# Starting the second feed-forward layer 50 chunk ticks, instead of 64, behind the first

### What is the reference?

```python
def act_quant(x):      # per token
    scale = 127.0 / clip(max(abs(x), axis=-1), 1e-05)
    return clip(round(x * scale), -128, 127) / scale
def weight_quant(w):   # ternary, one scale for the matrix
    scale = 1.0 / clip(mean(abs(w)), 1e-05)
    return clip(round(w * scale), -1, 1) / scale
def bit_linear(x, w):
    return einsum('bsd,hd->bsh', act_quant(x), weight_quant(w))

def attn(x):           # 9 shifted copies of v, gated
    v = einsum('bld,ed->ble', x, value_W)
    gates = sigmoid(x @ gate_W.T)                 # 9 x 1024 columns
    out = sum over 9 shifts of roll(v, -s) * gate_s
    return layernorm(out) * gamma + beta

def ffn(x):
    h = bit_linear(x, w1)                         # 1024 -> 4096
    h = silu(depthwise_conv1d(h, conv_w, conv_b)) # 3 taps along the tokens
    return bit_linear(h, w2)                      # 4096 -> 1024

x = x + layernorm(attn(layernorm(x)))
x = x + layernorm(ffn(layernorm(x)))
```

### What does the change do?

The distance between the layers, LAG, is counted in ticks instead of periods: the second layer of period p takes the ticks 32p + 50 to 32p + 81, and the whole feed-forward part has 402 ticks (FT) instead of 416. The ticks of the first layer, of the maximum and of the quantization stay where they are; statistics, eviction, add and store of the finished tiles move with the second layer (y_done). No instruction is added or dropped.

```diff
-LAG = 2
+LAG = 50
 W1T = HC * NP
-FT = HC * (NP + LAG)
+FT = HC * NP + LAG
 TAIL = 12
 
 
 def y_done(p, tt):
 
-    return HC * (p + LAG) + (HC * tt + HC - 1) // NTT[p]
+    return HC * p + LAG + (HC * tt + HC - 1) // NTT[p]
...
-                p, hc = divmod(f, HC)
-                p -= LAG
+                p, hc = divmod(f - LAG, HC)
                 if p >= 0:
                     for s in range(hc * NTT[p], (hc + 1) * NTT[p]):
                         tt, kc = divmod(s, HC)
...
                         if tt == 0 and kc % 4 == 0:
                             E.wait_ge(s_qc, 8 * p + kc // 4 + 1)
```

### Where does the old version spend its time?

One profiled execution on the slowest core, in us unless ns is written; L12 is line 12 of the kernel. 1 busy time (PEld: TensorE's weight loads), 2 busy tenths in 40 slices (PEclk: granted clock), 3 DMA queues, 4 the chain that ended last, 5 costly groups with the idle time before them and its releaser, 6 DMA issues.

```text
span 2244.0 us, 34727 instructions; the slowest of 8 cores (2199.2 to 2244.0 us)
## 1 busy us (share of the span) xinstructions
PE 2056.6 (92%) x10280; PEld 993.6 (44%) x10386; DVE 1590.5 (71%) x2326; ACT 1070.5 (48%) x1525; POOL 523.6 (23%) x855
## 2 busy tenths in 40 slices
PE   1998997899998999999999666999999999999998
PEld 0443443344443444444444322455555555555553
DVE  3236653387753698848995789788788788788782
ACT  0222323576755566556663675444444444444430
POOL 1000000265412465115651243101101101100111
PEclk9999998999999999999999998999999999999999
DMA  9898999999999799999986421111211111211112
GB/s 198 231 215 239 237 234 178 328 323 322 329 264 316 247 295 303 297 290 315 315 304 219 132 85 48 44 53 39 53 53 38 54 53 38 53 49 38 39 57 75
DMA packets 183844, 392.78 MB, mean 175 GB/s; under 512 B 82566, under 2 KB 91094, under 8 KB 177000
## 3 DMA queue, kind: packets, MB, share of 16 engines
q1 hardware_dynamic: 147736, 278.29, 42.1%
q10 hardware_dynamic: 34048, 91.27, 11.2%
q0 software_dynamic: 1872, 20.97, 6.0%
HBM read 308.03 MB, written 86.02 MB: 176 GB/s over the span
## 4 chain that ended last, share of the span: by engine, by line
PE 64%; DMA 14%; DVE 6%; issue 6%; SPq 4%; ACT 3%; POOL 1%; ACTq 0%; DVEq 0%; POOLq 0%
PE ps L1010 26%; PE ps L1063 18%; PE ps L1025 16%; DMA wf<-w_prep 4%; SPq L356 3%; DMA gate_t<-gw_dram 3%; DMA vr<-v_dram 2%; PE ps L996 2%; DMA x1T<-pr 1%; DMA v_dram<-gr 1%; DVE cv L646 1%; DMA gate_t<-gate_prep 1%; ACT gr L843 1%; DMA x1T<-x_dram 1%; ACT cv L870 1%
## 5 line engine op out<-in xcount | busy, mean ns | idle before, releaser
L1010 PE MATMUL ps<-gate_t,x1T 128*128 128x512 bf16 x4513 | 1000.5, 381 | 31.4 <-DMA gate_t<-gw_dram 16.8
L1010 PEld LDWEIGHTS ps<-gate_t,x1T 128*128 128x128 bf16 x4608 | 451.5, 98 | 578.0 <-issue 43.9
L1025 PE MATMUL ps<-k3w,m_t 128*128 128x386 bf16 (+1 forms) x2816 | 516.0, 328 | 63.5 <-DVE cv L646 62.9
L1063 PE MATMUL ps<-m_t,hs 128*128 128x512 fp8e4 x2048 | 489.3, 379 | 0.0
L843 ACT ACTIVATE gr<-ps 128x1024 bf16<-128x1024 f32 x288 | 290.6, 1016 | 361.5 <-PE ps L1010 296.4
L870 ACT ACTIVATE cv<-ps,cw_s 128x384 f32<-128x384 f32 (+1 forms) x352 | 200.4, 569 | 437.5 <-PE ps L1025 437.5
L1025 PEld LDWEIGHTS ps<-k3w,m_t 128*128 128x128 fp8e4 x2816 | 273.5, 99 | 295.2 <-issue 108.5
L620 DVE TENSOR_TENSOR pr<-gr,vr 128x1024 bf16<-128x1024 bf16 x256 | 175.8, 687 | 221.2 <-ACT gr L843 181.0
L625 DVE SCALAR_TENSOR_TENSOR cv<-ps,cw_s,cv 128x384 f32<-128x384 f32 (+1 forms) x352 | 210.5, 598 | 148.8 <-ACT cv L870 147.6
L1063 PEld LDWEIGHTS ps<-m_t,hs 128*128 128x128 bf16 x2048 | 200.0, 98 | 205.5
L640 DVE TENSOR_TENSOR acc<-acc,pr 128x1024 f32<-128x1024 f32 x224 | 272.5, 1217 | 0.0
(11 more groups left out here) (101 smaller groups left out, 1459.2 us busy)
## 6 DMA issues: line engine op xcount, KB each, us to landing
vr<-v_dram SPq DMA_DIRECT2D x288, 256.0 KB, 9.7
wf<-w_prep SPq DMA_DIRECT2D x128, 512.0 KB, 10.6
gate_t<-gw_dram SPq DMA_DIRECT2D x27, 2048.0 KB, 13.0
gate_t<-gate_prep POOLq DMA_DIRECT2D x9, 2048.0 KB, 19.6
gw_dram<-gate_t ACTq DMA_DIRECT2D x9, 2048.0 KB, 16.1
xt<-x_tm SPq DMA_DIRECT2D x32, 512.0 KB, 9.7
x_dram<-acc ACTq DMA_DIRECT2D x32, 512.0 KB, 8.0
xt<-x_dram SPq DMA_DIRECT2D x32, 512.0 KB, 3.7
```

Of the source, the lines that this page charges most:

```text
L1010: mm = E.matmul(ps[:, u + h, :], x1T[:, t % 9, kc, :], gate_t[:, unit % 2, kc, 512 * h:512 * h + 512], start=(kc == 0), stop=(kc == DC - 1))
L1025: mm = E.matmul(ps[:, 4 + f % 3, 0:w], m1_t[:, hc, 128 * kc:128 * kc + 128], k3w[p % 2][:, kc, 0:w], start=(kc == 0), stop=(kc == DC - 1))
L1063: mm = E.matmul(ps[:, u + h, :], hs[p % 3][:, kc, 128 * tt:128 * tt + 128], m2_t[:, kc, 512 * h:512 * h + 512], start=(kc == 0), stop=(kc ...
```

### What were the times without the change?

| | |
|---|---|
| time, median of three runs | 2229.07 us (lowest 2227.94) |
| profiled execution's own time | 2245.52 us |
| its span on the slowest core (core 2) | 2244.0 us |
| spans of the eight cores | 2199.2 to 2244.0 us |
| mean granted TensorE clock of the cores | 0.98 to 0.993 of full speed |
| busy share: TensorE (PE) / VectorE (DVE) / ScalarE (ACT) | 92% / 71% / 48% |
| idle time of PE just before the first layer's matmuls (L1025) | 63.5 us, of it 62.9 us ended by the third tap on DVE (L646) |

### What did the forecast say?

TensorE was taken to bound the kernel where both layers run (busy 92.55 of 93 us), VectorE the first period's quantization ahead of that. The terms 39 + 6 - 18 = +27 us gave 2256 us, between 2238 and 2280.

### Faster or slower?

The kernel now needs 1.5% more time.

The changed kernel took 2264.71 us (median of six runs) and the kernel before 2233.6 us in the same number of runs: a ratio of 1.0146, 95% interval 1.0123 to 1.017. The ratio leaves out two executions of each kernel that ran in a slower state of the chip (2325 to 2549 us); the means of the other four are 2263.7 and 2231.1 us, so the change costs about 33 us. The profiled execution took 2261.1 us, and the slowest core (core 7) has a span of 2259.5 us.

The account below looks back on a forecast made before the run.

Parts of the forecast that it names:

- The gain at the end: End of the part, second layer alone: 14 ticks of 1.30 us move forward, so the end comes 18 us earlier.
- The wait: Second to tenth period: the second layer waits for the last piece's cast, about 4.3 us each, +39 us for nine.
- TensorE doesn't win the wait back: Rest of each later period: TensorE is full, so the stall of about 4.3 us is not recovered.
- The reason behind the size: Last cast, tick 59: VectorE trails TensorE by up to three ticks; stall 3.3 + 1.2 - 0.3, about 4.3 us.
- the 1.2 us: Each later period's quantization: tile ends shift, so one more residual add of 1.22 us falls among it.
- the 0.3 us: Each later period: the wait that the new stall replaces, taken off the stall as 0.3 us.
- The front: First period's quantization, from its last cast on: some 5 ticks paced by TensorE's 2.6 us instead of VectorE, +6 us.
- Clock dips: Behind the stalls: a lower granted clock could add time, no size given; the half-idle stretch was granted 0.83 only.
- The rival of the prediction: Later periods: stalls only take up existing slack, the end comes 18 us earlier, 2211 us; no separate chance given.

### Why was the prediction right?

The prediction said 2256 us, between 2238 and 2280, and slower than before; measured were 2264.71 us.

The main cause of the measured loss is a new wait of TensorE, the engine that bounds this part, for the last casts of each period's quantization on VectorE. At a distance of 50 ticks TensorE waits three times in each period, 0.23 + 0.60 + 2.64 us, restarts after each (0.16 us), and the period takes 89.12 us instead of 85.16. With the distance at 52, and nothing else altered, TensorE waits for no cast, the period is 85.59 us, and the kernel is slightly faster than before (ratio 0.9973, interval 0.9949 to 0.9997).

- **The gain at the end: right.** The prediction took 14 ticks of the second layer at 1.30 us, 18 us, from the end. The stretch behind the last period's broadcast became 18.4 us shorter (66.00 to 47.64).
- **The wait: right in place and nearly in size.** The prediction read from the old timeline when the last cast is written (1743.2) and when the second layer would want it (1739.9), and came to 4.3 us a period, 39 us for nine (its terms, 3.3 + 1.2 - 0.3, add up to 4.2, which makes 38). Measured are 3.96 us a period, and with the slow ticks below 34.8 + 5.5 = 40.3 us for the nine.
- **TensorE doesn't win the wait back: right.** VectorE had slack later in the period (it idled 3.31 us directly after the last cast), but TensorE had none: nearly all of its other instructions follow each other at the distance of before.
- **The reason behind the size: half right.** The prediction laid the late cast to VectorE's backlog, added 1.2 us for a residual add that moves into the quantization, and took off 0.3 us for a wait for a third tap that the new one would replace. That wait is still there (0.28 us, at another tick). With the add put behind the last cast, the last wait was 2.62 us instead of 2.64. With half of the quantization left out the two smaller waits went, and the last stayed at 2.43 us. What the prediction missed is a second limit: the last cast stands in VectorE's program behind the second tap of the first-layer chunk of the same tick (59), and TensorE makes that chunk directly before it wants the cast. The way through ScalarE's tap (0.58 us), two taps, a mask and the cast was 2.7 us long even with half of the quantization left out, when VectorE stood idle ahead of it. With the quantization placed ahead of the taps the wait fell to 1.60 us, and with half of the quantization as well it was gone (period 84.49 us). In the changed kernel both limits lie within 0.13 us of each other, which is why a sum from the backlog alone came out nearly right. That the size came out is luck in part: the 1.2 us had no effect of its own, the 0.3 us was not saved, and the restarts (three of 0.16 us) were not in the sum.
- **The front: mis-sized, and for another reason.** The prediction put +6 us on the first period's quantization, where the second layer's ticks were to fill idle time of TensorE; its reason was that some ticks there would be paced by TensorE instead of VectorE, and it counted no wait for a cast in this period. Measured are +10.3 us, from the first broadcast to the second. At a distance of 52, where TensorE waits for no cast, the same stretch took 90.1 to 91.1 us on the eight cores against 88.5 to 89.5 before, +1.6 us; so most of the rest goes with the waits. At 50 TensorE waits twice (2.53 and 4.00 us) and then runs at the lower clock for some matmuls: eight of the first layer took 2.69 us behind the first of these waits and 2.55 us behind the second, against 1.47 us elsewhere.
- **Clock dips: named as a risk, and there.** In two of the eight whole periods the first ticks behind the last wait ran slower, and the period took 90.80 us instead of 89.12. On the slowest core of the changed kernel, TensorE's timeline behind one of these waits:

```profile
1570.57 1.02 PE L1062 MATMUL ps<-m_t,hs 128*128 128x512 fp8e4 x4 [2.64 <-DVE hs L777]
1571.43 2.42 PE L1025 MATMUL ps<-k3w,m_t 128*128 128x386 bf16 x8
1573.64 2.23 PE L1062 MATMUL ps<-m_t,hs 128*128 128x512 fp8e4 x6
1575.71 1.47 PE L1025 MATMUL ps<-k3w,m_t 128*128 128x386 bf16 x8
```

  The windows give the granted clock of the same stretch (seventh figure after the window, in parts of full speed), once behind the wait without slow ticks and once behind this one:

```profile
1480.80:1486.00 5.20, 4.55 (x25) 2.47 (x26) 1.89 (x5) 1.09 (x2) 0.00 (x0) 1.00 0.01 2
...
1570.50:1576.00 5.50, 5.43 (x20) 2.45 (x21) 1.32 (x3) 1.09 (x2) 0.00 (x0) 0.69 0.00 0
```

  The mean of 0.69 is a mixture of the full clock (2.4 GHz) and half of it (1.2 GHz). The slow ticks cost 1.69 us each time they come; that is how a wait of a few us cost more than its own length here.
- **The rival of the prediction**, that the waits only take up slack and the time falls to 2211 us, did not come about at a distance of 50. At 52 something near it did (2221.21 us).

VectorE takes its instructions strictly in the order of its program: with half of the quantization it stood idle for 0.70 us ahead of a tap while the values for the cast behind that tap were ready. The Trainium skill says the same in "PSUM — Partial Sum Buffer", section "Engine vs sequencer instructions": the queues of ScalarE, VectorE and GpSimd are strict FIFO. The trace agrees.

What stays open: why slow ticks follow some of the waits and not others of the same length, and what the new order of VectorE's program is worth at a distance of 64 or 52, which was not run.

### What carries over to other kernels?

Before two stages are brought closer together, find for the last piece of the hand-over where it stands in the producer's program, what stands ahead of it there, and what of that hangs on something which the consumer itself issues just before it waits. Such a round trip can stay when the producer gets less to do: here half of the quantization left 2.43 us of the last wait of 2.64 us. Compare, in the old timeline, when each piece is written and when the consumer would want it; the difference is a first estimate of the wait, once per period, if the consumer is the engine that bounds the stage. A tick or two of distance, or moving the hand-over ahead of the other work of its tick, can be worth more than the whole shortening: 50, 51 and 52 ticks made periods of 89.12, 87.14 and 85.59 us, where 64 had 85.16.

### What did the runs show of the hardware?

A short wait of TensorE sometimes cost more than itself. Behind waits of 2.64 us the next matmuls ran slower in two of eight periods on the slowest core of the changed kernel (+1.69 us each) and in one or two on the others. With half of the quantization left out the one wait of 2.43 us was followed by such ticks in every period: 88.89 us, where the 84.49 us of a period without the wait (the quantization also moved ahead of the taps), 2.43 us of wait and 0.16 us of restart make 87.08; the eight matmuls of the first layer behind the wait took 2.57 us instead of 1.47, at a granted clock of 0.69. So the length of the wait alone doesn't decide. With one wait of 1.27 us, once 1.62 us (a distance of 51), or 1.60 us (the quantization ahead of the taps) to a period, no slow ticks were seen in the eight whole periods of the slowest core.
